# Adding the first feed-forward bias on the tensor engine, and splitting the first query weights on the vector engine

## The chip, the cores and the metric

The kernel runs on one Trainium2 chip, as one program on all 8 cores. Each core takes one of 8 batches; all weights are repeated on every core, and the cores exchange nothing. The time is the device time of the slowest core, in microseconds (us). TensorE (PE) does matrix products into PSUM, which has 8 banks of 128 rows by 512 floats. VectorE (DVE), ScalarE (ACT) and GpSimd (POOL) do element-wise work, and SyncE (SP) issues the loads and stores. Each engine runs its own instruction list in order, and waits at semaphores for the others.

## What is computed

A block of cross attention followed by a feed-forward block, both with residuals:

```python
x = x + xattn(layernorm(x), ctx)     # 16 heads, rms-normed q and k, softmax over 1601 keys
x = x + ffn(layernorm(x))            # per core: x is 256 x 256

def bitlinear158(x, w, b):
    xq = act_quant(rms_norm(x))      # round(x * 127/max|x|) / that scale, per row
    wq = weight_quant(w)             # weights of -1, 0, 1 times one mean
    return xq @ wq.T + b
h = silu(bitlinear158(x, w1, b1))    # 256 -> 1024
h = gelu(h)
h = layer_norm(h, ln_g, ln_b)
return bitlinear158(h, w2, b2)       # 1024 -> 256
```

## The kernel before

The 256 rows of a core are two tiles (t = 0, 1) of 128 rows. Three stages follow one another.

**Head.** x is centred, turned and split into a high half (bfloat16) and a low half (what is left of it). The query weights Wq come in four quarters; a product is made of three partial products, high by high, low by high and high by low. The low half of the first quarter, `wq_lo`, is written by GpSimd (`wq_lower(0)`, L404) as soon as the quarter has landed. In `project` (L1200 to L1204) TensorE first does the four products that need only the high half, then waits for `wq_lo_made`. ScalarE squares the projections (L465).

**Middle.** 104 steps (8 units of two heads, 13 key tiles each) run in a hand-written order: scores on TensorE (L1161 to L1163), exponentials on ScalarE (L524), the low half of the probabilities (L685) and their running sum (L882) on VectorE, the product with the context on TensorE. Projections and other jobs sit between the steps at places listed in `AT`. VectorE's extra work is placed by step number n in its loop, among it the low halves of later weights, `wkT_lower(g)`, `wq_lower(g)` and `wk_lower(g)`; for g = 1 the first two stand at step 4.

**Tail.** It begins when VectorE has added the last attention output to `x_res` (L906). For each tile `ffn_front` (L950 to L957) makes the statistics, the row maximum and the integers `f_q1`; `ffn_scale1` (L967 to L970) makes the scale `f_s1` of the row. For tile 0 VectorE rounds; for tile 1 ScalarE does (`quantise_second`, L564 and L566). These are chains of 128x1 instructions, and `link` puts a semaphore between each and the next; `both` deals out two chains alternately, so that one fills the other's waits. TensorE turns `f_q1` (L1333) and multiplies by w1 into two banks of 512 columns for each tile (`ffn_up`, L1340, 2 matmuls for a bank). Then, bank by bank:

- VectorE: h = bank * `f_s1` + b1 into SBUF (`ffn_hidden_in`, L977)
- ScalarE: tanh(h/2) (L576); VectorE: (tanh + 1) * h (`ffn_silu`, L984); ScalarE: gelu of half of that, with its sum (L582)
- VectorE: the mean (L997, L998); ScalarE: the variance (L588); VectorE: centring by the mean (L1002), a root, y (`ffn_y`, L1015), its maximum (L1017), the second rounding; TensorE: the down product (L1354, L1365); VectorE: the output (L1040)

While it has nothing to do in the tail, TensorE runs matmuls on zeros (`keep_busy`, L1371): 18 before the first turn, 8 after the up products, 14 once `f_y_made[0]` is signalled, 5 between the down products.

Of the kernel before, what the change touches and what calls it, by code (L numbers as in the profile page):

```python
# [23 lines left out]
def xattn_ffn(nc, x, ctx, ctxT, Wq, Wk, WkT, WvT, Wo, gq, gk, w1T_in, b1, ln_g, ln_b, w2T_in, b2, out):  # L24
# [128 lines left out]
    with es:  # L153
# [53 lines left out]
        f_s1, f_s2 = sb("f_s1", [P, QT]), sb("f_s2", [P, QT])  # L207
        f_ms, f_nm = sb("f_ms", [P, QT]), sb("f_nm", [P, QT])
# [37 lines left out]
        def quad(g):  # L246
            return slice(g * W, (g + 1) * W)
# [49 lines left out]
        f_up_done, f_h_made, f_silu, f_gelu = by_tile("f_up_done"), by_tile("f_h_made"), by_tile("f_silu"), by_tile("f_gelu")  # L297
        f_tanh = by_tile("f_tanh")
        f_y_made, f_squared = by_tile("f_y_made"), by_tile("f_squared")
# [3 lines left out]
        x_scale_made, x_scaled = sem("x_scale_made"), sem("x_scaled")  # L303
# [17 lines left out]
        BUSY_BANK = (3, 7)  # L321
        G_BANK = 7
# [51 lines left out]
        def _(pool):  # L374
# [27 lines left out]
            def wq_lower(g):  # L402
                pool.wait_ge(ld_wq[g], 16)
                pool.tensor_tensor(wq_lo[:, :, quad(g)], wq_f[:, :, quad(g)], wq_hi[:, :, quad(g)], ALU.subtract).then_inc(wq_lo_made, 1)  # L404

# [19 lines left out]
            pool.wait_ge(xln_made, QT)  # L425
            wq_lower(0)
# [8 lines left out]
        def _(act):  # L435
# [124 lines left out]
            def quantise_second():  # L560


                act.wait_ge(x_scale_made, 1)
                act.activation(xln[:, 1, :], xln[:, 1, :], ACT.Identity, scale=f_f1[:, 1:2], bias=round_up[:, 0:1]).then_inc(x_scaled, 1)  # L564
                act.wait_ge(x_scaled, 1)
                act.activation(f_q1[:, 1, :], xln[:, 1, :], ACT.Identity, bias=round_down[:, 0:1]).then_inc(f_q1_made[1], 1)  # L566

# [3 lines left out]

            def tanh(t, c):

                act.wait_ge(f_h_made[t], c + 1)
                cols = slice(c * W, (c + 1) * W)
                act.activation(f_b[:, t, cols], f_a[:, t, cols], ACT.Tanh, scale=0.5).then_inc(f_tanh[t], 1)  # L576

            def gelu(t):
                for c in range(FH):
                    act.wait_ge(f_silu[t], c + 1)  # L580
                    cols = slice(c * W, (c + 1) * W)
                    act.activation(f_a[:, t, cols], f_b[:, t, cols], ACT.Gelu, scale=0.5, accum_out=f_sum[:, t, c:c + 1]).then_inc(f_gelu[t], 1)  # L582
# [78 lines left out]
        def _(dve):  # L661
# [282 lines left out]
            def ffn_front(t):  # L944
# [11 lines left out]
                if t:  # L956
                    dve.sem_inc(x_scale_made, 1)  # L957
                else:
                    for ins in quantise(f_q1[:, t, :], xln[:, t, :], xln[:, t, :], f_f1[:, col]):
                        if ins is not None:  # L960
                            ins.then_inc(f_q1_made[t], 1)
                        yield

            def ffn_scale1(t):
# [5 lines left out]
                yield from link(dve.tensor_scalar(f_s1[:, col], f_s1[:, col], 1.0 / 127.0, w_mean[:, 0:1], ALU.mult, ALU.mult))  # L970

            def ffn_hidden_in(t, c):
                dve.wait_ge(f_up_done[t], c + 1)
                if t == 0 and c == 0:
                    dve.wait_ge(ld["bias"], 64)
                cols = slice(c * W, (c + 1) * W)
                dve.scalar_tensor_tensor(out=f_a[:, t, cols], in0=bank[:, UP_BANK[t][c], :], scalar=f_s1[:, t:t + 1], in1=b1_bc[:, cols],  # L977
                                         op0=ALU.mult, op1=ALU.add).then_inc(f_h_made[t], 1)

            def ffn_silu(t, c):  # L980
# [3 lines left out]
                dve.scalar_tensor_tensor(out=f_b[:, t, cols], in0=f_b[:, t, cols], scalar=1.0, in1=f_a[:, t, cols],  # L984
# [82 lines left out]
            def front_and_scale(t):  # L1067

                scale = ffn_scale1(t)
                for i, _ in enumerate(ffn_front(t)):  # L1070
                    if i >= 2:
                        next(scale, None)
                    yield
# [13 lines left out]
            for n in range(STEPS + LAG):  # L1087
# [36 lines left out]
            scale = ffn_scale1(0)  # L1124
            for i, _ in enumerate(ffn_front(0)):
                if i >= 2:
                    next(scale, None)
            whole(both(front_and_scale(1), scale))
            bias2(0)
            bias2(1)  # L1130
            for t in range(QT):
                for c in range(FH):
                    ffn_hidden_in(t, c)
                if t == 0:
                    for c in range(FH):
                        ffn_silu(0, c)
            mean = ffn_mean(0)
            next(mean)
            ffn_silu(1, 0)
            whole(mean)  # L1140
            ffn_silu(1, 1)
# [7 lines left out]
            whole(root)  # L1149
# [8 lines left out]
        def _(pe):  # L1158
# [176 lines left out]

            def ffn_up(t, c):
# [119 lines left out]
```

## Time and profile before

| | us |
|---|---|
| median of 3 runs | 268.56 (268.39 to 271.29) |
| the profiled execution, its own time | 267.85 |
| its span on the slowest core (core 2) | 266.1 |
| spans of the other cores | 263.8 to 265.0 |
| busy on core 2: TensorE, VectorE, ScalarE, GpSimd | 240.5, 226.7, 216.0, 9.1 |

The span runs from the first to the last instruction of a core; the profiled execution's time is 1.75 us longer than the longest span. A row of the timeline gives the start, the duration, the engine, the line and operation, out<-in with the shape, a count where several in a row are merged, and in brackets the idle time of that engine ahead of it and what ended it.

### The profile page before, as it was taken

Reading aid. Unit: us, or ns where it says so; the run is one execution under the profiler, and the core shown is the slowest. Engines: PE = TensorE matmul, PEld = TensorE weight load, DVE = VectorE, ACT = ScalarE, POOL = GpSimd, SP = SyncE. Lnnn points to the kernel's source line nnn. Section 1 sums busy time; section 2 is a strip of 40 time slices with the busy share of each in tenths; the row PEclk is TensorE's granted clock in tenths of the full one; section 3 lists DMA queues with packets and bytes.
Section 4 is the critical chain, followed back from the end, with each engine's and each line's share of the span. In section 5 each row is a group of like instructions: output and inputs, shape, how many; then the busy total and the mean of one; then the engine's idle time right before and its main releaser. Section 6 shows DMA issues by size and latency. Waiting matters only on the chain.

```text
span 266.1 us, 4338 instructions; the slowest of 8 cores (263.8 to 266.1 us)
## 1 busy us (share of the span) xinstructions
PE 240.5 (90%) x1214; PEld 116.8 (44%) x1214; DVE 226.7 (85%) x523; ACT 216.0 (81%) x756; POOL 9.1 (3%) x19
## 2 busy tenths in 40 slices
PE   8597999998999999998999999999999999984193
PEld 2243434444454454444454454455554445431041
DVE  3469599999898678798797899999999988899895
ACT  2297999999879998999779878899799996617763
POOL 2211500000000000000000000000000000000000
PEclk9999999999999999999999999999999999999779
DMA  6999970000000000000000004900000000000001
GB/s 126 289 209 331 293 229 18 2 0 0 2 2 0 0 1 2 0 1 4 0 0 2 1 0 124 340 12 0 0 4 1 0 2 0 0 0 1 0 2 39
DMA packets 5609, 13.58 MB, mean 51 GB/s; under 512 B 399, under 2 KB 2642, under 8 KB 5074
## 3 DMA queue, kind: packets, MB, share of 16 engines
q1 hardware_dynamic: 5582, 13.31, 17.4%
q8 instruction: 10, 0.16, 0.2%
q14 instruction: 13, 0.11, 0.1%
q10 hardware_dynamic: 4, 0.00, 0.0%
HBM read 13.04 MB, written 0.26 MB: 50 GB/s over the span
## 4 chain that ended last, share of the span: by engine, by line
PE 54%; DVE 18%; ACT 16%; issue 6%; DMA 3%; POOL 1%; DVEq 0%; SPq 0%; ACTq 0%; POOLq 0%
PE bank L1161 16%; PE bank L1163 16%; PE bank L1162 15%; ACT squares_out L465 8%; ACT p_f L524 5%; DMA wq_all<-in_Wq 3%; DVE acc L882 3%; PE bank L1323 2%; DVE p_lo L685 2%; PE bank L1249 1%; DVE p_f L1015 1%; DVE f_am L1017 1%; PE bank L1204 1%; DVE p_f L984 1%; DVE p_f L977 1%
## 5 line engine op out<-in xcount | busy, mean ns | idle before, releaser
L524 ACT ACTIVATE p_f<-bank,g_both,rk 128x256 f32<-128x256 f32 (+1 forms) x208 | 108.6, 598 | 18.9 <-PE bank L1163 17.7
L685 DVE TENSOR_TENSOR p_lo<-p_f 128x512 bf16<-128x512 f32 (+1 forms) x97 | 67.6, 698 | 16.0 <-ACT p_f L524 15.0
L465 ACT ACTIVATE squares_out<-bank 128x128 bf16<-128x128 f32 x224 | 60.9, 337 | 1.1 <-PE bank L1204 1.0
L882 DVE TENSOR_TENSOR acc<-acc,p_f 128x512 f32<-128x512 f32 (+1 forms) x88 | 59.9, 681 | 0.9
L465 ACT ACTIVATION_READ_ACCUMULATOR squares_out<-bank 128x1 f32 x224 | 54.6, 270 | 0.0
L1161 PE MATMUL bank<-qp_hi,cT_hi 128*128 128x512 bf16 (+1 forms) x104 | 39.3, 377 | 0.8 <-DVE qp_lo L685 0.8
L1163 PE MATMUL bank<-qp_hi,cT_lo 128*128 128x512 bf16 (+1 forms) x104 | 39.3, 378 | 0.0
L1162 PE MATMUL bank<-qp_lo,cT_hi 128*128 128x512 bf16 (+1 forms) x104 | 39.3, 378 | 0.0
L1161 PE MATMUL bank<-p_f,c_hi 128*128 128x512 bf16 (+1 forms) x97 | 37.6, 388 | 0.7 <-ACT o_f L437 0.5
L1163 PE MATMUL bank<-p_f,c_lo 128*128 128x512 bf16 (+1 forms) x97 | 37.6, 387 | 0.0
L1162 PE MATMUL bank<-p_lo,c_hi 128*128 128x512 bf16 (+1 forms) x97 | 36.6, 377 | 0.0
L1161 PE MATMUL bank<-wk_f,cT_hi 128*128 128x512 bf16 x52 | 20.2, 389 | 3.2 <-DVE wvo_lo L685 1.3
L1163 PE MATMUL bank<-wk_f,cT_lo 128*128 128x512 bf16 x52 | 20.1, 386 | 0.0
L1162 PE MATMUL bank<-wk_lo,cT_hi 128*128 128x512 bf16 x52 | 19.6, 377 | 0.0
L1371 PE MATMUL bank<-zeros,identb 128*128 128x512 bf16 x45 | 12.5, 436 | 7.8 <-DVEq L1016 7.8
L1162 PEld LDWEIGHTS bank<-qp_lo,cT_hi 128*128 128x128 bf16 (+1 forms) x104 | 10.1, 97 | 14.5 <-issue 2.0
L1161 PEld LDWEIGHTS bank<-qp_hi,cT_hi 128*128 128x128 bf16 (+1 forms) x104 | 10.1, 97 | 14.3 <-issue 1.4
L1163 PEld LDWEIGHTS bank<-qp_hi,cT_lo 128*128 128x128 bf16 (+1 forms) x104 | 10.1, 97 | 12.3
L1163 PEld LDWEIGHTS bank<-p_f,c_lo 128*128 128x128 bf16 (+1 forms) x97 | 9.3, 96 | 12.6
L906 DVE SCALAR_TENSOR_TENSOR x_res<-bank,rec,x_res 128x256 f32<-128x256 f32 x32 | 13.9, 476 | 0.6 <-PE bank L1163 0.5
L1161 PEld LDWEIGHTS bank<-p_f,c_hi 128*128 128x128 bf16 (+1 forms) x97 | 9.4, 97 | 10.3 <-ACT o_f L437 1.4
L1162 PEld LDWEIGHTS bank<-p_lo,c_hi 128*128 128x128 bf16 (+1 forms) x97 | 9.4, 97 | 9.0 <-issue 0.3
(188 smaller groups left out, 345.7 us busy)
## 6 DMA issues: line engine op xcount, KB each, us to landing
wq_all<-in_Wq SPq DMA_DIRECT2D x4, 512.0 KB, 13.5
wo_f<-in_Wo SPq DMA_DIRECT2D x1, 2048.0 KB, 17.6
wk_f<-in_Wk SPq DMA_DIRECT2D x4, 256.0 KB, 10.6
wvT<-in_WvT SPq DMA_DIRECT2D x1, 1024.0 KB, 14.8
wq_all<-in_w1T SPq DMA_DIRECT2D x1, 1024.0 KB, 7.1
wq_all<-in_w2T SPq DMA_DIRECT2D x1, 1024.0 KB, 10.1
ctx_f<-in_ctx SPq DMA_DIRECT2D x1, 768.0 KB
wkT_f<-in_WkT SPq DMA_DIRECT2D x1, 768.0 KB, 12.2
```

Of the source, the lines that this page charges most:

```text
L465: ins = act.activation(squares_out[:, n % 2, h], src[:, h], ACT.Square, accum_out=sums[:, j:j + 1])
L524: e = act.activation(p_f[0:rows, t, q], bank[0:rows, s, q], ACT.Exp, scale=rk[0:rows, g, at + j:at + j + 1], bias=guard[0:rows])
L685: dve.tensor_tensor(dst, src, hi, ALU.subtract).then_inc(made, 1)
L882: dve.tensor_tensor(acc[0:rows, u % 2, :], a, p_f[0:rows, t, :], ALU.add).then_inc(added, 1)
L906: ins = dve.scalar_tensor_tensor(out=x_res[:, c % QT, :], in0=bank[:, bank_at(i), j * DIM:(j + 1) * DIM], scalar=rec[:, u % 2, c:c + 1], i ...
L977: dve.scalar_tensor_tensor(out=f_a[:, t, cols], in0=bank[:, UP_BANK[t][c], :], scalar=f_s1[:, t:t + 1], in1=b1_bc[:, cols], op0=ALU.mult, ...
L984: dve.scalar_tensor_tensor(out=f_b[:, t, cols], in0=f_b[:, t, cols], scalar=1.0, in1=f_a[:, t, cols], op0=ALU.add, op1=ALU.mult).then_inc( ...
L1161: pe.matmul(dst, a_hi, b_hi, start=start, stop=False)
L1162: pe.matmul(dst, a_hi, b_lo, start=False, stop=False)
L1163: return pe.matmul(dst, a_lo, b_hi, start=False, stop=stop)
L1323: last = pe.matmul(dst, ctx_f[0:rows, t, :], p_f[0:rows, t, :], start=start, stop=stop)
L1371: pe.matmul(bank[:, b, :], identb[:], zeros[:], start=True, stop=True)
```

## The change

- **Bias by TensorE.** `ffn_scale1` now ends in half the scale, `f_half`, and its reciprocal `f_r1`. TensorE turns `f_r1` (128x1) into a row of 1x128 (`ffn_row`), ScalarE copies it, halved, to `f_row` (`row_made`), and a third matmul on each up bank adds `f_row` (1 row by 128, float32) times b1 (1 row by 512, float32) to it. The bank then holds h divided by the scale.
- **No h.** `ffn_hidden_in` is gone. tanh reads the bank with scale `f_half` (a column of the row scales); silu multiplies by the bank itself; gelu takes scale `f_half`.
- **Both tiles are rounded on VectorE**; `quantise_second` is gone. The front deals two links of the scale chain to each of its own, and the two tiles follow one another instead of overlapping.
- **Order behind it.** On ScalarE the row copy and both tanh of tile 0 come before the turn copy of tile 1. On VectorE the mean of tile 1 comes after y of tile 0, and its centring is waited for before `f_y_made[0]` is signalled.
- **Head.** VectorE makes the low half of Wq's first quarter, after `xlnT_lo`; GpSimd's `wkT_lower(0)` waits for it.
- **Middle.** `wkT_lower(1)` moves from step 4 to step 13.

```diff
-            def wq_lower(g):                                  # on GpSimd
-                pool.wait_ge(ld_wq[g], 16)
-                pool.tensor_tensor(wq_lo[:, :, quad(g)], ...).then_inc(wq_lo_made, 1)
-            pool.wait_ge(xln_made, QT)
-            wq_lower(0)
+            pool.wait_ge(wq_lo_made, 1)
             wkT_lower(0)
...
+            def row_made(t):                                  # ScalarE
+                act.wait_ge(f_r1_turned[t], 1)
+                copy(f_row[0:1, t, :], bank[0:1, ROW_BANK[t], 0:P], scale=0.5).then_inc(f_row_made[t], 1)
             def tanh(t, c):
-                act.wait_ge(f_h_made[t], c + 1)
+                act.wait_ge(f_up_done[t], c + 1)
-                act.activation(f_b[:, t, cols], f_a[:, t, cols], ACT.Tanh, scale=0.5)
+                act.activation(f_b[:, t, cols], bank[:, UP_BANK[t][c], :], ACT.Tanh, scale=f_half[:, t:t + 1])
...
             q1_turned(0)
-            quantise_second()
-            q1_turned(1)
+            row_made(0)
             for c in range(FH):
                 tanh(0, c)
+            q1_turned(1)
+            row_made(1)
             gelu(0)
...
-                yield from link(dve.tensor_scalar(f_s1[:, col], f_s1[:, col], 1.0 / 127.0, w_mean[:, 0:1], ALU.mult, ALU.mult))
+                yield from link(dve.tensor_scalar(f_half[:, col], f_s1[:, col], 0.5 / 127.0, w_mean[:, 0:1], ALU.mult, ALU.mult))
+                yield from link(dve.reciprocal(f_r1[:, col], f_half[:, col]))
+                dve.sem_inc(f_r1_made[t], 1)
...
                 if JOBS[i] == ("x", QT - 1, 0):
+                    wq_lower(0)                                # VectorE
                     cT_lower(0)
...
-                    if n == (4 if g == 1 else B - 10):
+                    if n == (NT if g == 1 else B - 10):
                         wkT_lower(g)
...
+            whole(front_and_scale(0))
+            whole(front_and_scale(1))
+            for c in range(FH):
+                ffn_silu(0, c)
             bias2(0)
             bias2(1)
...
+            whole(ffn_mean(0))
+            for c in range(FH):
+                ffn_silu(1, c)
             whole(ffn_centre(0))
-            whole(both(ffn_root(0), ffn_mean(1)))
-            second, root = ffn_centre(1), ffn_root(1)
+            whole(ffn_root(0))
             y = ffn_y(0)
             next(y)
-            next(second)
-            whole(both(y, chain(second, root)))
+            whole(ffn_mean(1))
+            whole(ffn_centre(1))
+            whole(both(y, ffn_root(1)))
...
+            def ffn_row(t):                                    # TensorE
+                pe.wait_ge(f_r1_made[t], 1)
+                pe.transpose(bank[0:1, ROW_BANK[t], 0:P], f_r1[:, t:t + 1], ident[:]).then_inc(f_r1_turned[t], 1)
             def ffn_up(t, c):
...
+                pe.wait_ge(f_row_made[t], 1)
+                pe.wait_ge(ld["bias"], 64)
+                pe.matmul(bank[:, UP_BANK[t][c], :], f_row[0:1, t, :], b1_bc[0:1, c * W:(c + 1) * W], start=False, stop=True).then_inc(f_up_done[t], 1)
```

VectorE in the head, before, behind the low half of x (`xlnT_lo`); `cT` is the turned context:

```order
L685 TENSOR_TENSOR xlnT_lo<-bank,xlnT_hi 128x2x128 x2
L685 TENSOR_TENSOR cT_lo<-wT,cT_hi 128x640
L685 TENSOR_TENSOR wk_lo<-wk_f 128x512
L715 COPY g_both<-bank 128x2
L787 TENSOR_SCALAR n2q<-n2q,ln_v 128x2 x2
```

The same place now:

```order
L683 TENSOR_TENSOR xlnT_lo<-bank,xlnT_hi 128x2x128 x2
L834 TENSOR_TENSOR wq_lo<-wq_all 128x2x512
L683 TENSOR_TENSOR cT_lo<-wT,cT_hi 128x640
L683 TENSOR_TENSOR wk_lo<-wk_f 128x512
L713 COPY g_both<-bank 128x2
```

One instruction, `wq_lo`, has come in between the low half of x and that of the context.

VectorE at the start of the tail, before; `f_am` is the row maximum, `f_nv`, `f_h` and `f_z` belong to the chain of the scale, `f_q` is the first tile's rounded result:

```order
L952 TENSOR_SCALAR xln<-x_res,f_mv 128x256
L967 TENSOR_SCALAR f_nv<-f_mv 128x1
L953 TENSOR_REDUCE f_am<-xln 128x1
L733 TENSOR_SCALAR f_h<-f_nv 128x1
L954 TENSOR_SCALAR f_f<-f_am 128x1
L734 TENSOR_SCALAR f_z<-f_h 128x1
L955 RECIPROCAL f_f<-f_f 128x1
L735 SCALAR_TENSOR_TENSOR f_h<-f_z,f_nv 128x1
L941 TENSOR_SCALAR xln<-xln,f_f 128x256
L736 SCALAR_TENSOR_TENSOR f_z<-f_h,f_z 128x1
L942 TENSOR_SCALAR f_q<-xln 128x256
L738 SCALAR_TENSOR_TENSOR f_h<-f_z,f_nv 128x1
```

The same place now, from the maximum on:

```order
L951 TENSOR_REDUCE f_am<-xln 128x1
L732 TENSOR_SCALAR f_z<-f_h 128x1
L733 SCALAR_TENSOR_TENSOR f_h<-f_z,f_nv 128x1
L952 TENSOR_SCALAR f_f<-f_am 128x1
L734 SCALAR_TENSOR_TENSOR f_z<-f_h,f_z 128x1
L736 SCALAR_TENSOR_TENSOR f_h<-f_z,f_nv 128x1
L953 RECIPROCAL f_f<-f_f 128x1
L737 SCALAR_TENSOR_TENSOR f_h<-f_h 128x1
L738 SCALAR_TENSOR_TENSOR f_z<-f_h,f_z 128x1
L939 TENSOR_SCALAR xln<-xln,f_f 128x256
L964 TENSOR_SCALAR f_s<-f_am,f_z 128x1
L965 TENSOR_SCALAR f_half<-f_s,w_mean 128x1
```

`f_q` and then `f_r` follow, and only then the second tile's statistics. Ahead of `f_q` stand ten instructions of the scale's chain where five stood.

TensorE at the up products of the first tile, before (with what each waits for):

```order
L1333 MATMUL bank<-identb,f_q 128x128 [waits f_q1_made0]
L1333 MATMUL bank<-identb,f_q 128x128
L1340 MATMUL bank<-wT,f_q1T 128x512 [waits w_ternary,f_q1T_made0]
L1340 MATMUL bank<-wT,f_q1T 128x512
L1340 MATMUL bank<-wT,f_q1T 128x512 [waits w_ternary,f_q1T_made0]
```

The same place now:

```order
L1314 MATMUL bank<-identb,f_q 128x128 [waits f_q1_made0]
L1314 MATMUL bank<-identb,f_q 128x128
L1319 MATMUL bank<-ident,f_r 1x128 [waits f_r1_made0]
L1325 MATMUL bank<-wT,f_q1T 128x512 [waits w_ternary,f_q1T_made0]
L1325 MATMUL bank<-wT,f_q1T 128x512
L1329 MATMUL bank<-b_bc,f_row 128x512 [waits ld_bias,f_row_made0]
L1325 MATMUL bank<-wT,f_q1T 128x512 [waits w_ternary,f_q1T_made0]
```

Each bank has a third matmul, which waits for the row, and the turn of the row stands ahead of the first.

## Rows read from the trace of the kernel before

**Rows 1.** Spans of all cores (two of the eight): us from first to last instruction, clock

```profile
core 1: 264.0 us, clock 0.979
core 2: 266.1 us, clock 0.987
```

**Rows 2.** Page: the chain that ended last, shares of the span by engine

```profile
PE 54%; DVE 18%; ACT 16%; issue 6%; DMA 3%; POOL 1%; DVEq 0%; SPq 0%; ACTq 0%; POOLq 0%
```

**Rows 3.** Timeline of core 2, the head (start, us, engine line operation)

```profile
10.26 1.90 POOL L404 TENSOR_TENSOR wq_lo<-wq_all 128x1024 bf16<-128x1024 f32 x1 [7.67 <-DMA wq_all<-in_Wq]
...
11.88 0.95 DVE L685 TENSOR_TENSOR cT_lo<-wT,cT_hi 128x640 bf16<-128x640 f32 x1 [2.93 <-ACT cT_hi L437]
...
12.21 0.61 PE L1204 MATMUL bank<-wq_lo,xlnT_hi 128*128 128x512 bf16 x2 [0.90 <-POOL wq_lo L404]
...
12.85 0.28 ACT L465 ACTIVATE squares_out<-bank 128x128 bf16<-128x128 f32 x1 [1.00 <-PE bank L1204]
```

**Rows 4.** Timeline of core 1, the same place

```profile
8.40 0.76 DVE L685 TENSOR_TENSOR xlnT_lo<-bank,xlnT_hi 128x256 bf16<-128x256 f32 x2 [2.07 <-ACT xlnT_hi L437]
...
10.13 0.59 PE L1204 MATMUL bank<-wq_lo,xlnT_hi 128*128 128x512 bf16 x2
```

**Rows 5.** Core 2, instructions by line and shape (count, busy us, mean ns)

```profile
L836 DVE TENSOR_TENSOR wq_lo<-wq_all 128x1024 bf16<-128x1024 f32 x3 | 3.7, 1218 | 0.0
...
L977 DVE SCALAR_TENSOR_TENSOR p_f<-bank,f_s,b_bc 128x512 f32<-128x512 f32 x4 | 2.8, 742 | 0.0
```

**Rows 6.** Timeline of core 2, TensorE behind VectorE's step 13

```profile
61.08 0.40 PE L1161 MATMUL bank<-wk_f,cT_hi 128*128 128x512 bf16 x1 [1.32 <-DVE wvo_lo L685]
```

**Rows 7.** Timeline of core 2, the tail up to the second tile's turn

```profile
234.23 0.43 DVE L950 BATCH_NORM_STATS2 f_st<-x_res 128x6 f32<-128x256 f32 x1
...
236.52 0.29 DVE L942 TENSOR_SCALAR f_q<-xln 128x256 bf16<-128x256 f32 x1
...
237.63 1.04 PE L1340 MATMUL bank<-wT,f_q1T 128*128 128x512 bf16 x4 [0.48 <-ACT f_q1T L437]
...
240.19 0.29 PE L1333 MATMUL bank<-identb,f_q 128*128 128x128 bf16 x2 [1.52 <-ACT f_q L566]
```

**Rows 8.** Timeline of core 2, two dependent small instructions on VectorE

```profile
261.08 0.15 DVE L734 TENSOR_SCALAR f_z<-f_h 128x1 int32<-128x1 int32 x1
261.27 0.22 DVE L735 SCALAR_TENSOR_TENSOR f_h<-f_z,f_nv 128x1 f32<-128x1 f32 x1
```

**Rows 9.** Timeline of core 2, TensorE: a float32 product of 512 columns, and the next

```profile
175.59 1.02 PE L1323 MATMUL bank<-p_f,ctx_f 128*128 128x512 f32 x2
176.45 0.38 PE L1161 MATMUL bank<-qp_hi,cT_hi 128*128 128x512 bf16 x1
```

**Rows 10.** Timeline of core 2, the tail from the second tile's tanh on

```profile
244.55 1.29 ACT L576 ACTIVATE p_f<-p_f 128x512 f32<-128x512 f32 x2
...
246.12 0.69 DVE L984 SCALAR_TENSOR_TENSOR p_f<-p_f 128x512 f32<-128x512 f32 x1 [0.15 <-DVE f_nm L998]
...
250.15 1.28 DVE L1015 SCALAR_TENSOR_TENSOR p_f<-p_f,f_z,wk_f 128x1024 f32<-128x1024 f32 x1
251.36 1.28 DVE L1002 SCALAR_TENSOR_TENSOR p_f<-p_f,f_nm,wk_f 128x1024 f32<-128x1024 f32 x1
...
252.55 1.21 DVE L1017 TENSOR_REDUCE f_am<-p_f 128x1 f32<-128x1024 f32 x1
```

**Rows 11.** A stretch of core 2 (us, PE PEld DVE ACT POOL busy, PEclk, DMA)

```profile
238.00:240.00 2.00, 0.67 (x4) 0.10 (x1) 1.78 (x13) 0.97 (x2) 0.00 (x0) 1.00 0.00 0
```

**Rows 12.** Timeline of core 2, TensorE and VectorE around the down products

```profile
251.55 5.31 PE L1371 MATMUL bank<-zeros,identb 128*128 128x512 bf16 x14 [7.83 <-DVEq L1016]
256.72 0.45 PE L1354 MATMUL bank<-identb,f_q 128*128 128x128 bf16 x5
...
261.14 1.07 PE L1365 MATMUL bank<-wT,wk_lo 128*128 128x256 bf16 x8 [0.23 <-ACT wk_lo L437]
...
262.86 0.87 DVE L1040 SCALAR_TENSOR_TENSOR xln<-bank,f_s,x_res 128x256 f32<-128x256 f32 x2
```

More of the change, by code:

```diff
@@ L207, in xattn_ffn @@
         f_s1, f_s2 = sb("f_s1", [P, QT]), sb("f_s2", [P, QT])
+        f_r1, f_half = sb("f_r1", [P, QT]), sb("f_half", [P, QT])
+        f_row = sb("f_row", [1, QT, P])
         f_ms, f_nm = sb("f_ms", [P, QT]), sb("f_nm", [P, QT])
@@ L558, in ternary @@
                     yield
[L560 to L566, printed above, removed]
             def q1_turned(t):
@@ L570, in q1_turned @@
                 copy(f_q1T[:, t].rearrange("p k q -> p (k q)"), bank_bf16(TURN1_BANK[t])[:, 0:KC * P]).then_inc(f_q1T_made[t], 1)
+            def row_made(t):
+                act.wait_ge(f_r1_turned[t], 1)
+                copy(f_row[0:1, t, :], bank[0:1, ROW_BANK[t], 0:P], scale=0.5).then_inc(f_row_made[t], 1)
             def tanh(t, c):
-                act.wait_ge(f_h_made[t], c + 1)
+                act.wait_ge(f_up_done[t], c + 1)
                 cols = slice(c * W, (c + 1) * W)
-                act.activation(f_b[:, t, cols], f_a[:, t, cols], ACT.Tanh, scale=0.5).then_inc(f_tanh[t], 1)
+                act.activation(f_b[:, t, cols], bank[:, UP_BANK[t][c], :], ACT.Tanh, scale=f_half[:, t:t + 1]).then_inc(f_tanh[t], 1)
             def gelu(t):
@@ L581, in gelu @@
                     cols = slice(c * W, (c + 1) * W)
-                    act.activation(f_a[:, t, cols], f_b[:, t, cols], ACT.Gelu, scale=0.5, accum_out=f_sum[:, t, c:c + 1]).then_inc(f_gelu[t], 1)
+                    act.activation(f_a[:, t, cols], f_b[:, t, cols], ACT.Gelu, scale=f_half[:, t:t + 1], accum_out=f_sum[:, t, c:c + 1]).then_inc(f_gelu[t], 1)
             def variance(t):
@@ L955, in ffn_front @@
                 yield from link(dve.reciprocal(f_f1[:, col], f_f1[:, col]))
[L956 to L962, printed above, removed]
+                for ins in quantise(f_q1[:, t, :], xln[:, t, :], xln[:, t, :], f_f1[:, col]):
+                    if ins is not None:
+                        ins.then_inc(f_q1_made[t], 1)
+                    yield
             def ffn_scale1(t):
@@ L983, in ffn_silu @@
                 cols = slice(c * W, (c + 1) * W)
-                dve.scalar_tensor_tensor(out=f_b[:, t, cols], in0=f_b[:, t, cols], scalar=1.0, in1=f_a[:, t, cols],
+                dve.scalar_tensor_tensor(out=f_b[:, t, cols], in0=f_b[:, t, cols], scalar=1.0, in1=bank[:, UP_BANK[t][c], :],
                                          op0=ALU.add, op1=ALU.mult).then_inc(f_silu[t], 1)
@@ L1072, in front_and_scale @@
                         next(scale, None)
+                        next(scale, None)
                     yield
@@ L1339, in ffn_up @@
                 for k in range(KC):
-                    last = pe.matmul(bank[:, UP_BANK[t][c], :], f_q1T[:, t, k, :], w1T[:, k, c * W:(c + 1) * W], start=(k == 0), stop=(k == KC - 1))
-                last.then_inc(f_up_done[t], 1)
+                    pe.matmul(bank[:, UP_BANK[t][c], :], f_q1T[:, t, k, :], w1T[:, k, c * W:(c + 1) * W], start=(k == 0), stop=False)
+                pe.wait_ge(f_row_made[t], 1)
+                pe.wait_ge(ld["bias"], 64)
+                pe.matmul(bank[:, UP_BANK[t][c], :], f_row[0:1, t, :], b1_bc[0:1, c * W:(c + 1) * W], start=False, stop=True).then_inc(f_up_done[t], 1)
             def ffn_turn2(t):
-                if t == 1:
-                    pe.wait_ge(f_h_made[0], FH)
+                pe.wait_ge(f_silu[t], FH)
                 for k in range(FC):
@@ L1400, in _ @@
                 ffn_turn1(t)
+                ffn_row(t)
                 for c in range(FH):
```

32 lines of the change are left out of this document (3 added, 29 removed).

## The prediction

> **What bounds the kernel now.** I read the spans of the cores first, then the page's chain of waits, then the timeline at the three places that the edits touch. The spans differ by 2.1 us [rows 1], and core 2 is the slowest. The chain is more than half TensorE [rows 2]: the middle, from about 68 us to the last attention output, is paced by matmuls, and no edit shortens it. What can move the time is what comes before that (the head) and after it (the tail), where TensorE waits for others.
>
> In the head of core 2 the first quarter of Wq lands at 10.26; GpSimd then needs 1.90 for its low half, and TensorE, which has done its four high products, stands idle for 0.90 before the two low products at 12.21. ScalarE's first squares wait for those [rows 3]. On core 1 the quarter had come earlier, and the same two products start at 10.13 without a wait [rows 4]. The difference of 2.08 here and of 2.1 in the spans [rows 1] tells me that a delay in the head is carried to the end whole.
>
> In the tail the reader is to see a relay. VectorE makes tile 0's integers by 236.81, TensorE's up products start at 237.63, and tile 1's turn starts at 240.19 [rows 7]; from there the work goes bank by bank through h, tanh, silu and gelu. The second tile's last silu starts at 246.12, y of tile 0 at 250.15, tile 1's centring at 251.36 and the maximum at 252.55 [rows 10]. The sum is made against the profiled execution, 267.85; the median, 268.56, is 0.71 more, which I add at the end.
>
> **The change part by part.**
>
> *Head.* The same instruction on VectorE, for the other quarters, takes 1.22 [rows 5] against 1.90: `wq_lo` is there 0.68 earlier, which is less than the 0.90 that TensorE idles, so it takes all of it. VectorE is idle for 2.93 before the context's low half at 11.88 [rows 3], and 10.26 + 1.22 ends at 11.48: nothing behind it is late. GpSimd's `wkT_lower(0)` now waits for `wq_lo_made`, which comes earlier than its own work before. Term: -0.68. Bounds: -0.90, the whole idle time, and +0.2, on a core like core 1: there `xlnT_lo` holds VectorE until 9.16, so `wq_lo` would end near 10.35, where TensorE wanted it at 10.13 [rows 4].
>
> *Middle.* `wkT_lower(1)` has 512 columns, half of the 1.22 instruction, so about 0.6. Taken from step 4 it returns at step 13, and TensorE waits for VectorE just behind that (1.32 at 61.08) [rows 6]. VectorE carries a backlog through all these steps, so its work up to 61.08 is the same sum in another order: 0. Bounds: 0 to +0.6, if the time that comes free at step 4 ends in a wait for an exponential, so that step 13 pays alone.
>
> *First tile's front.* Ahead of `f_q` stand five more links of the scale chain. Dependent links follow at 0.19, or some 0.25 behind the longer kind (0.22 long, with the same 0.04 to the next) [rows 8]: five cost 0.95 to 1.25, and I take 1.1. So tile 0's integers are ready at 237.9 instead of 236.81, and `f_r1` 0.1 later. Tile 1 begins only then: with the same 3.7 that tile 0 needs (234.23 to 237.9) its integers are ready at 241.7, and TensorE starts its turn 1.5 later than the 240.19 of before [rows 7].
>
> *Up products.* From tile 0's integers to its first up product pass 0.82 (236.81 to 237.63) [rows 7]; `ffn_row` and the row's copy lie beside the turn and TensorE's first two products of the bank. A bank was two products of 0.22 (four in 1.04, less an overhang of 0.16). The bias adds a float32 product of 512 columns. The nearest row has one of 128 rows: 0.86 until the next starts, and 1.02 until it ends [rows 9]. This one has a single row, for which the trace has no price; the bounds are 0.22, a plain product, and 0.86. It is nearest to the float32 row, as the columns and the type are the same, and I take 0.86. A bank then takes 1.30: tile 0's are done at 237.9 + 0.82 + 2.6 = 241.3, tile 1's, with 0.1 for ScalarE still in tile 0's tanh, at 241.7 + 0.9 + 2.6 + 0.16 = 245.4.
>
> *tanh and silu.* Four passes for h fall away, 0.74 each [rows 5], 3.0 of VectorE's time. Their place is taken by waiting: the last tanh ends at 245.4 + 0.65 = 246.05 (the old one at 244.55 + 1.29 = 245.84), and the last silu starts at 246.1, where it was at 246.12 [rows 10]. It waited 0.15 for the mean then; the mean is earlier now and hidden. From a bank the silu should take the 0.74 of the old reader of that bank, not 0.69: +0.05. So the gain on h is given back entirely by the float32 products and the later front. Tile 0's passes, the first-half gelus and the two additions of b2 lie in VectorE's waiting time.
>
> *Means and y.* The root of tile 0 is no longer held for tile 1's gelu, so y should start about 0.4 before 250.15. But tile 1's mean, two links, now stands behind y, and the centring starts near the old 251.36; the maximum now waits until it has ended, 0.1 later than 252.55 [rows 10]. Sum of the tail: +0.05 + 0.1 = +0.15.
>
> *A queue behind that.* `f_y_made[0]` is now signalled after the centring, at 252.7 instead of 251.5, and TensorE's fourteen zero products wait for it. They took 5.31, against 14 x 0.22 = 3.1 at full speed, and ended just before the turn at 256.72 [rows 12]. From 252.7 they would end between 255.8 and 258.0, so the first turn and what follows it on ScalarE come up to 1.2 late. The cover is VectorE's last chain: the output of tile 1 runs from about 263.3 (262.86 and half of 0.87), and its product ends at 262.21 [rows 12], which leaves 1.1. I price it at 0; without that cover it costs 1.2.
>
> *The clock under the up products.* Before, TensorE paused for 1.52 ahead of 240.19 [rows 7], and the granted clock of that stretch is 1.00, the 2.4 GHz level [rows 11]. The new pauses here are shorter (236.8 to 237.9), and there is more work between them, so the sum stands at full speed. The Trainium skill ("TensorE: Matmul & The Clock Gate", Part 1) has the lower clock as the default state, released by activity. By the row the sum gets nothing for it; by the rule, if the pause cost the clock, what the second rival below says.
>
> *Sum.* -0.68 + 0.15 = -0.53: 267.85 becomes 267.3, and the median 268.0.
>
> **The rivals.**
>
> *No head gain (0.17).* If in the timed runs the slowest core is one whose quarter of Wq lands early, only the losses are left: 268.56 + 0.15, or + 0.35 with core 1's 0.2, so 268.7 to 268.9. For it speaks that core 1 does not wait [rows 4]; against it that the slowest core is the one that waits, as a late quarter is what makes a core slow [rows 1, 3].
>
> *Half clock under the up products (0.05); this one is slower.* At 1.2 GHz a bank takes 2.6. Tile 0's end at 243.9, tile 1's at 243.9 + 0.82 + 5.2 + 0.16 = 250.1, 4.7 later than in the sum: 268.0 + 4.7 = 272.7. It decides for slower by over 1% when three of the four banks run so (3 x 1.3 = 3.9, where 2.7 + 0.5 are needed). The pause of 1.52 at clock 1.00 speaks against it [rows 7, 11].
>
> *A wait in the place of the old one (0.13).* The late `f_y_made[0]` is not covered (+1.2), or step 13 pays its 0.6: 268.6 to 269.2. For it speaks that the covers are thin, 1.1 and a balance of VectorE and ScalarE.
>
> *The tail gains (0.13).* If the one-row product takes 0.22 and not 0.86, tile 1's two banks are 1.3 sooner, and silu, the root, y and the second gelu move up with them: 268.0 - 1.2 = 266.8; at half that, 267.4. Against it speaks that type and columns set the price in the nearest row [rows 9].
>
> **How the numbers follow.** The forecast case has 0.47, 267.6 to 268.4 by itself. What is left, 0.05, is for what I don't see, and I halve it over both sides. The range from 266.8 to 269.3 takes in all cases but half clock and the unseen. A measurement of this kernel can tell about 1% from no change, 2.7 us: no case but half clock is outside. Chances: faster 0.04, within 1% 0.88, slower 0.08.
>
> **What would show it.** Right: TensorE's idle time before its first low products falls from 0.90 to near 0.2 on core 2's like, and ScalarE's first squares come 0.7 sooner after the landing of the quarter; four float32 products of about 0.86 in the up stage; VectorE waiting there for tanh, with the last silu some 12 us behind the last attention output, as before. Wrong: idle time on TensorE grown behind VectorE's step 13; a granted clock of 0.5 between the first up product and the last; a one-row product far from 0.86; the last output waiting for the down product. The forecast falls if the last silu comes more than 1 us earlier or later, counted from the tail's start, than before.

## The result and the profile after

The changed kernel takes 272.86 us (median of 20 runs, 271.09 to 275.17) against 268.91 for the kernel before in the same comparison (20 runs): 1.0161 times as long, 95% interval [1.014, 1.0182]. It is slower by over 1%, by 4.3 us, where 268.0 was forecast, within 266.8 to 269.3, and 0.08 was given to slower. The ratio leaves out slow executions, which occur with either kernel (before, up to 301.15), so its 4.3 us differ from the 3.95 between the medians.

The profiled execution is no outlier: every core but one has a span of 269.2 or more, where all but the slowest had 263.8 to 265.0 before. The fastest and the slowest of its cores:

```profile
core 0: 267.1 us, clock 0.974
...
core 6: 270.3 us, clock 0.956
```

On the page of the slowest, core 6, TensorE has gained busy time (251.8 us, where the slowest core had 240.5 before), and the granted clock is low in one stretch near the end, slices 36 to 38 of 40, or about 236 to 257 us (the first row below). In the chain of waits TensorE has 63% where it had 54% [rows 2], and the bias products, L1329, have an entry of their own with 3% of the span (the last two rows):

```profile
PEclk9999999999999999999999999999999999955569
...
PE 63%; ACT 18%; DVE 11%; issue 4%; DMA 3%; SPq 0%; DVEq 0%; ACTq 0%
PE bank L1142 17%; PE bank L1144 16%; PE bank L1143 16%; ACT squares_out L463 8%; ACT p_f L522 6%; PE bank L1329 3%; DMA wq_all<-in_Wq 3%; PE bank L1304 2%; PE bank L1356 2%; PE bank L1230 2%; DVE p_lo L683 1%; PE bank L1325 1%; DVE p_f L991 1%; PE bank L1185 1%; PE bank L1182 1%
```

**The head did what it was to do.** Timeline of core 6: VectorE's low half of the first quarter, TensorE's first high product, and the two low products.

```profile
8.92 1.23 DVE L834 TENSOR_TENSOR wq_lo<-wq_all 128x1024 bf16<-128x1024 f32 x1 [0.49 <-DMA wq_all<-in_Wq]
...
9.03 0.39 PE L1181 MATMUL bank<-wq_all,xlnT_hi 128*128 128x512 bf16 x1 [1.16 <-DMA wq_all<-in_Wq]
...
10.20 0.61 PE L1185 MATMUL bank<-wq_lo,xlnT_hi 128*128 128x512 bf16 x2
```

From the quarter's landing to the low products pass 1.3 (8.92 to 10.20), where core 2 needed 1.95 before (10.26 to 12.21) [rows 3].

**The middle is unchanged.** From the first low product to the first tile's statistics (L950, now L948) the eight cores took 222.0 to 222.2 before, and 222.1 to 222.2 now.

**The tail has grown.** From those statistics to the end of the span it was 31.8 to 32.0 on every core; now it is 35.7 (core 0) to 37.9 (cores 6 and 7). Timeline of core 6, where the tail starts at 232.42, with its main stations:

```profile
232.42 0.43 DVE L948 BATCH_NORM_STATS2 f_st<-x_res 128x6 f32<-128x256 f32 x1
...
235.73 0.28 DVE L940 TENSOR_SCALAR f_q<-xln 128x256 bf16<-128x256 f32 x1
...
236.83 0.60 PE L1325 MATMUL bank<-wT,f_q1T 128*128 128x512 bf16 x2 [0.36 <-ACT f_q1T L435]
...
237.36 1.71 PE L1329 MATMUL bank<-b_bc,f_row 1*128 1x512 f32 x2
...
239.00 1.03 PE L1325 MATMUL bank<-wT,f_q1T 128*128 128x512 bf16 x2
...
239.97 2.07 PE L1329 MATMUL bank<-b_bc,f_row 1*128 1x512 f32 x2
...
241.97 0.39 PE L1314 MATMUL bank<-identb,f_q 128*128 128x128 bf16 x2
...
247.02 2.07 PE L1329 MATMUL bank<-b_bc,f_row 1*128 1x512 f32 x2
...
249.85 0.69 DVE L973 SCALAR_TENSOR_TENSOR p_f<-p_f,bank 128x512 f32<-128x512 f32 x1 [2.28 <-ACT p_f L573]
...
256.55 5.70 PE L1356 MATMUL bank<-zeros,identb 128*128 128x512 bf16 x14 [3.93 <-DVEq L1005]
...
259.55 1.15 ACT L599 ACTIVATE f_q<-p_f,round_down 128x1024 bf16<-128x1024 f32 x1
...
262.09 0.61 PE L1341 MATMUL bank<-identb,f_q 128*128 128x128 bf16 x8
...
267.61 0.48 DVE L1029 SCALAR_TENSOR_TENSOR xln<-bank,f_s,x_res 128x256 f32<-128x256 f32 x1 [0.23 <-PE bank L1350]
```

The reader is to see four things, counted from the tail's start. The first tile's integers end at 3.6, as worked out (3.67 in the prediction). The second tile's turn starts at 9.55 instead of the forecast 7.5, because TensorE is still in the first tile's bias products. The last silu starts at 17.4, where it was 11.9 before [rows 10] and forecast. And the fourteen zero products now end only as the turn starts at 262.09, 1.4 after its rounded data were there (259.55 + 1.15), so the second output waits for the down product: the cover of 1.1 is used up on this core.

The granted clock under it, core 6 by windows (columns as in [rows 11]; the clock is the third number from the end):

```profile
236.00:238.00 2.00, 1.57 (x6) 0.60 (x7) 1.72 (x10) 0.53 (x2) 0.00 (x0) 0.94 0.01 4
...
240.00:242.00 2.00, 2.00 (x4) 0.50 (x4) 0.69 (x1) 0.00 (x0) 0.00 (x0) 0.50 0.00 0
...
246.00:248.00 2.00, 2.00 (x4) 0.63 (x4) 0.69 (x1) 0.69 (x1) 0.00 (x0) 0.50 0.00 0
```

In the last two TensorE is busy for 2.00 of 2.00 us, and the clock is 0.50, the 1.2 GHz level. Between the two tiles it waits once, for 0.52. On core 0, where it fell latest after the tail's start, one bias product stands at each level:

```profile
236.35 1.12 PE L1329 MATMUL bank<-b_bc,f_row 1*128 1x512 f32 x2
237.40 0.61 PE L1325 MATMUL bank<-wT,f_q1T 128*128 128x512 bf16 x2
...
238.99 0.29 PE L1314 MATMUL bank<-identb,f_q 128*128 128x128 bf16 x2
...
241.07 2.07 PE L1329 MATMUL bank<-b_bc,f_row 1*128 1x512 f32 x2
...
243.08 1.03 PE L1325 MATMUL bank<-wT,f_q1T 128*128 128x512 bf16 x2
```

At full clock the next product starts 1.05 after it (the prediction took 0.86), at half clock 2.0. A bank is 0.54 + 1.05 = 1.59 at the one and 0.97 + 2.0 = 2.97 at the other.

**What the prediction had not looked at.** It read the clock of core 2 alone, and only from 238 to 240 us [rows 11], which is 3.8 to 5.8 after that core's tail start and ends before the second tile's turn. Of the kernel before, core 3 shows this (windows first, then TensorE's timeline at the same place):

```profile
238.00:240.00 2.00, 1.52 (x6) 0.53 (x7) 1.97 (x5) 0.77 (x2) 0.00 (x0) 0.69 0.01 4
240.00:242.00 2.00, 2.00 (x6) 0.74 (x5) 1.96 (x4) 1.88 (x5) 0.00 (x0) 0.50 0.00 0
242.00:244.00 2.00, 1.18 (x5) 0.32 (x3) 1.85 (x6) 1.75 (x5) 0.00 (x0) 0.96 0.00 0
```

```profile
237.97 0.28 PE L1333 MATMUL bank<-identb,f_q 128*128 128x128 bf16 x2 [1.52 <-ACT f_q L566]
238.73 1.89 PE L1340 MATMUL bank<-wT,f_q1T 128*128 128x512 bf16 x4 [0.48 <-ACT f_q1T L437]
240.41 2.76 PE L1371 MATMUL bank<-zeros,identb 128*128 128x512 bf16 x8
```

So the clock fell in the tail before the change too, on six of the eight cores, between 6.7 and 7.7 us after the tail's start (on core 0 only as the up products ended); cores 2 and 4 kept it through the up products. It cost little there: on core 3 the second tile's four products took 1.89 instead of 1.04, and the clock came back while the zero products ran behind them, or as these ended. In the changed kernel it falls on all eight, 5.3 to 8.3 us after the start, at about the same place, but it does not come back through the 6 to 11 us of up and bias products that follow; it is still at 0.50 when they end. On cores 3, 5 and 6 the eight zero products behind them, 3.6 us long, do not bring it back either; there it returns under the next fourteen, 27 to 29 us after the start.

### The profile page after: what moved, and what is told of

Same layout as the page of the kernel before. It is cut to its first block, busy times and chain, and to the rows that moved or that the text cites. A ratio compares the mean times of both kernels' runs of the same rounds, so it can differ in the third digit from the quotient of the medians.

```text
span 270.3 us, 4360 instructions; the slowest of 8 cores (267.1 to 270.3 us)
## 1 busy us (share of the span) xinstructions
PE 251.8 (93%) x1224; PEld 118.8 (44%) x1224; DVE 227.4 (84%) x524; ACT 215.7 (80%) x756; POOL 7.2 (3%) x18
## 4 chain that ended last, share of the span: by engine, by line
PE 63%; ACT 18%; DVE 11%; issue 4%; DMA 3%; SPq 0%; DVEq 0%; ACTq 0%
PE bank L1142 17%; PE bank L1144 16%; PE bank L1143 16%; ACT squares_out L463 8%; ACT p_f L522 6%; PE bank L1329 3%; DMA wq_all<-in_Wq 3%; PE bank L1304 2%; PE bank L1356 2%; PE bank L1230 2%; DVE p_lo L683 1%; PE bank L1325 1%; DVE p_f L991 1%; PE bank L1185 1%; PE bank L1182 1%
## 5 line engine op out<-in xcount | busy, mean ns | idle before, releaser
L1356 PE MATMUL bank<-zeros,identb 128*128 128x512 bf16 x45 | 14.6, 490 | 3.9 <-DVEq L1005 3.9
L1143 PEld LDWEIGHTS bank<-qp_lo,cT_hi 128*128 128x128 bf16 (+1 forms) x104 | 10.1, 97 | 14.5 <-issue 2.0
L1144 PEld LDWEIGHTS bank<-p_f,c_lo 128*128 128x128 bf16 (+1 forms) x97 | 9.3, 96 | 12.6
## 6 DMA issues: line engine op xcount, KB each, us to landing
wo_f<-in_Wo SPq DMA_DIRECT2D x1, 2048.0 KB, 18.1
```

What stands on the lines that cost most here:

```text
L1143: pe.matmul(dst, a_hi, b_lo, start=False, stop=False)
L1144: return pe.matmul(dst, a_lo, b_hi, start=False, stop=stop)
L1356: pe.matmul(bank[:, b, :], identb[:], zeros[:], start=True, stop=True)
```

## The experiments

Two theories were set against each other. *Rows* (theory R in the expectations): while TensorE spends its time in products of one row, the clock falls and does not come back, however busy the engine is. *Pause* (theory P): the 1.07 us without work ahead of the first turn cost the clock. In what follows "tail" is the span less the start of the first tile's statistics, and "last silu" is where the second tile's last silu ends, counted from that start: 12.6 before, 16.2 to 18.1 now.

**128 rows instead of one.** Row 0 is the row as it was, the other 127 are zeros.

```diff
-        f_row = sb("f_row", [1, QT, P])
+        f_row = sb("f_row", [P, QT, P])                    # zeroed by VectorE at the program's start
-                pe.matmul(bank[...], f_row[0:1, t, :], b1_bc[0:1, c * W:(c + 1) * W], ...)
+                pe.matmul(bank[...], f_row[:, t, :], b1_bc[:, c * W:(c + 1) * W], ...)
```

> The bias products of the changed kernel with 128 rows of weights instead of one (row 0 is the row as before, the other 127 are zeros): same count, same type, same columns, same result. Theory R (one-row products keep the clock down): in the changed kernel TensorE is busy without a gap from the first up product to the last, and yet its granted clock is 0.50 until the zero products run; with 128 rows the clock is at 1.00 there or comes back soon, a bank takes 1.6 us instead of 3.0, the tail (from the first tile's statistics to the end) falls from 35.7-38.0 to about 32.8, and the time from 272.9 to 268.2-269.0. Theory P (the pause of 1.07 us ahead of the first turn costs the clock, whatever products follow): clock 0.50 as before, tail 36-38, time 272.5-273.

Measured: 268.36 against 268.99, ratio 0.9999 [0.997, 1.0029]: the whole loss is gone. Timeline and windows of its core 0:

```profile
239.18 0.28 PE L1317 MATMUL bank<-identb,f_q 128*128 128x128 bf16 x2 [1.07 <-DVE f_q L942]
...
239.94 0.60 PE L1328 MATMUL bank<-wT,f_q1T 128*128 128x512 bf16 x2 [0.37 <-ACT f_q1T L436]
...
240.39 1.02 PE L1332 MATMUL bank<-b_bc,f_row 128*128 128x512 f32 x2
...
241.24 0.59 PE L1328 MATMUL bank<-wT,f_q1T 128*128 128x512 bf16 x2
...
242.99 0.28 PE L1317 MATMUL bank<-identb,f_q 128*128 128x128 bf16 x2 [0.30 <-DVE f_q L942]
```

```profile
240.00:242.00 2.00, 2.00 (x7) 1.01 (x8) 1.84 (x12) 0.59 (x2) 0.00 (x0) 1.00 0.01 4
...
244.00:246.00 2.00, 2.00 (x8) 1.02 (x7) 1.43 (x5) 1.98 (x5) 0.00 (x0) 1.00 0.04 8
```

The clock stays at 1.00 through the up and bias products of all four banks, on every core; it first falls 15.4 us after the tail's start or later, while TensorE has nothing to do. The pause of 1.07 ahead of the first turn is still there (first row), so with 128-row products it does not cost the clock. A bank takes 1.30 (239.94 to 241.24), where 1.6 was expected: with 128 rows the same float32 product costs 0.85 until the next starts, with one row 1.05; the two up products beside it take 0.45 here and 0.54 there. The last silu ends at 12.43 and the tail is 32.0 to 32.4. *Rows* holds.

**Filling the pause.** The number of zero products at the tail's start goes from 18 to 23.

```diff
-    BUSY = (18, 8, 14, 5)
+    BUSY = (23, 8, 14, 5)
```

> The changed kernel with 23 zero products instead of 18 at the start of the tail, so that TensorE does not pause ahead of the first turn. Theory R (one-row products): the clock falls all the same during the bias products, the tail stays at 36-38 us, the time at 272.5-273. Theory P (the pause): the clock stays at 1.00 through the up products, tail about 32.8, time 268.2-269.0.

Measured: 272.30 against 268.99, 1.0145 [1.0085, 1.0205] (4 runs). On core 6 the zero products now reach to the turn (first two rows), and the clock falls all the same (windows):

```profile
230.21 5.13 PE L1356 MATMUL bank<-zeros,identb 128*128 128x512 bf16 x22
235.32 0.28 PE L1314 MATMUL bank<-identb,f_q 128*128 128x128 bf16 x2
```

```profile
238.00:240.00 2.00, 1.66 (x7) 0.45 (x5) 1.76 (x8) 1.10 (x3) 0.00 (x0) 1.00 0.00 0
240.00:242.00 2.00, 1.61 (x4) 0.41 (x4) 1.45 (x4) 1.88 (x7) 0.00 (x0) 0.83 0.03 8
242.00:244.00 2.00, 2.00 (x4) 0.60 (x4) 0.83 (x3) 0.69 (x1) 0.00 (x0) 0.50 0.00 0
```

It falls 7.4 to 9.7 us after the tail's start instead of 5.3 to 8.3, and the tail is 35.2 to 36.4. The pause has a part in when the clock falls, not in whether it does: *pause* is out as the main cause. Between the two profiled executions it is 1.5 us of the median core's tail (37.2 and 35.7).

**No bias products.** They are left out, with b1; the row and its copy stay.

> The changed kernel without the four bias products (b1 is left out of the computation); the row, its turn and its copy stay. It prices them in all. Theory R: the clock behaves as before the change (where it falls, it comes back with the zero products); a bank takes 0.5, the second tile's last silu ends some 11 us after the tail's start instead of 17.5, the tail is 30.3-30.8, the time 266.2-267. Theory P: clock 0.50 from the first up product on, banks of 1.0, last silu some 12 us after the start, tail about 31.5, time 267.3-268.

Measured: 267.67, 0.9963 [0.9936, 0.999]; last silu 11.8, tail 31.3 to 31.9. On all eight cores the clock fell around the second tile's turn or up products (5.9 to 8.8 us after the tail's start), as it did before the change on six, and it came back while the zero products ran, or as they ended. The tail was expected at 30.3 to 30.8. The gain is smaller than expected, for two reasons that the trace shows: ScalarE's gelu of the first tile then stands ahead of the second tanh, and on four cores the second output waits for the down product. So against no bias at all, the 128-row products cost 0.7 at the last silu, and the one-row products 4.4 to 6.4.

**The head alone**, in the kernel before:

```diff
-            pool.wait_ge(xln_made, QT)
-            wq_lower(0)                                   # GpSimd
+            pool.wait_ge(wq_lo_made, 1)
...
                 if JOBS[i] == ("x", QT - 1, 0):
+                    wq_lower(0)                                # VectorE
                     cT_lower(0)
```

> The kernel before with the head's edit alone (low half of Wq's first quarter on VectorE). On cores whose quarter lands late TensorE's low products should come 1.17 us after its first high product instead of 1.95, on cores whose quarter lands early 1.17 instead of 0.92. If this reaches the end: 268.1-268.5 against 268.9, as the slowest core is mostly one of the late ones. The rival, that the slowest core is then another one: 268.7-269.1.

Measured: 268.70, 0.9995 [0.9964, 1.0025]. In the trace the low products follow 1.13 to 1.17 after the first high product on all eight cores, as expected; before it was 1.95 on the four even ones and 0.92 on the odd ones. In the time a gain of 0.7 lies within the interval, and so does none.

**One-row products in the kernel before.** One behind each of its up banks, into a bank that nobody reads.

```diff
                 last.then_inc(f_up_done[t], 1)
+                pe.wait_ge(ld["bias"], 64)
+                pe.matmul(bank[:, 5, :], ident[0:1, :], b1_bc[0:1, c * W:(c + 1) * W], start=True, stop=True)
```

> The kernel before, with nothing changed but one float32 product of one row by 512 columns added behind each of its four up banks, into a bank that nobody reads. Theory R (one-row products keep the clock down): the clock falls to 0.50 and stays there until the zero products, the second tile's turn starts 6.6 to 8.0 us after the tail's start instead of 5.97, its last silu ends at 14 to 15.5 instead of 12.58, the time is 270.5 to 272 against 268.9. The rival, that something else in the changed kernel holds the clock down: each added product costs 1.05, the last silu ends where it did, time 268.8-269.2.

Measured: 269.28 against 269.16, 1.0016 [0.9979, 1.0054]: the time of the rival, with the clock of *rows*. Timeline and windows of core 3:

```profile
245.09 2.07 PE L1343 MATMUL bank<-b_bc,ident 1*128 1x512 f32 x2
247.09 3.59 PE L1373 MATMUL bank<-zeros,identb 128*128 128x512 bf16 x8
```

```profile
239.00:240.00 1.00, 1.00 (x4) 0.36 (x4) 0.86 (x5) 0.84 (x2) 0.00 (x0) 1.00 0.00 0
...
243.00:244.00 1.00, 1.00 (x2) 0.00 (x0) 1.00 (x2) 1.00 (x3) 0.00 (x0) 0.50 0.00 0
```

The clock falls on all eight cores, and comes back only in or behind the zero products. What I had priced wrongly is who waits: nothing reads these products, the last of them stands ahead of nothing that h needs, and VectorE is busy with the first tile until 9.6 us after the start anyway. The last silu ends where it did on three cores, and up to 1.6 later (14.2) on the others. A low clock costs time only where a product on it is waited for; in the changed kernel every bias product is.

**One row in bfloat16**, one record where the float32 product shows two:

```diff
-        f_row = sb("f_row", [1, QT, P])
+        f_row = sb("f_row", [1, QT, P], BF16)
-... b1_bc[0:1, c * W:(c + 1) * W] ...
+... uppers(b1_bc[:])[0:1, c * W:(c + 1) * W] ...
```

> The changed kernel with the bias products in bfloat16, still one row by 512 columns (the row and b1 are cut to bfloat16). Theory: it is the time spent in one-row products that counts, and one pass of 0.22-0.27 is short: a bank takes 0.8, the clock goes as in the kernel before, the last silu ends 11.8-12.1 us after the tail's start, tail 31.4-32.0, time 267.4-268.2. Rival: any one-row product keeps the clock down: 0.50 until the zero products, banks of 1.5, last silu at 13-13.5, tail 33, time 269-269.5.

Measured: 269.01, 0.9981 [0.9944, 1.0018]; last silu 12.4 to 12.9, between the two expectations. At full clock the next product starts 0.33 after it. The clock falls on all cores, but TensorE has long pauses here (on core 1 1.07 ahead of the first turn and 1.02 ahead of the second), as in the kernel without bias: this run does not tell the row from the pauses.

**The order of VectorE behind the second silu, as before the change**, on the 128-row version:

```diff
-            whole(ffn_root(0))
+            root = ffn_root(0)
+            for _ in range(3):
+                next(root)
+            whole(both(root, ffn_mean(1)))
+            second, root = ffn_centre(1), ffn_root(1)
             y = ffn_y(0)
             next(y)
-            whole(ffn_mean(1))
-            whole(ffn_centre(1))
-            whole(both(y, ffn_root(1)))
+            next(second)
+            whole(both(y, chain(second, root)))
+            whole(root)
```

> The changed kernel with 128-row bias products, and with the order of VectorE behind the second silu as it was before the change: the second tile's mean dealt into the first tile's root, its centring interleaved with y, so that y is signalled before the centring has ended. Theory (the change of this order costs 0.5): the first maximum starts 17.9 us after the tail's start instead of 18.48, the fourteen zero products 1.2 sooner, and no output waits for the down product any more; tail 31.4-31.6 against 32.0-32.4, time 0.5 below the version with 128 rows alone. Rival: the order is worth nothing, as the root then waits for gelu as it did before: tail 32.0.

Measured: 268.18 against 269.16, 0.995 [0.9913, 0.9987]. Timeline of core 1, whose tail starts at 232.19:

```profile
248.90 4.88 PE L1363 MATMUL bank<-zeros,identb 128*128 128x512 bf16 x14 [4.01 <-DVEq L1007]
...
254.16 0.61 PE L1348 MATMUL bank<-identb,f_q 128*128 128x128 bf16 x8 [0.37 <-ACT f_q L601]
...
260.20 0.88 DVE L1031 SCALAR_TENSOR_TENSOR xln<-bank,f_s,x_res 128x256 f32<-128x256 f32 x2
```

The zero products start 16.7 after the tail's start (18.4 with 128 rows alone), the turn waits on this core for ScalarE again (on four others still for the zero products, by up to 0.7, which no output waits for), and the outputs start at 28.0 instead of 28.8: this order was worth 0.8 of the tail.

**The fronts dealt out as before, too.**

```diff
-            whole(front_and_scale(0))
-            whole(front_and_scale(1))
+            scale = ffn_scale1(0)
+            for i, _ in enumerate(ffn_front(0)):
+                if i >= 2:
+                    next(scale, None)
+            whole(both(front_and_scale(1), scale))             # one link of the scale to each of the front's
```

> As the version with 128 rows and the old order, and with the fronts of the two tiles dealt out as before the change (one link of the scale chain to each of the front's, the rest of the first tile's scale in the second tile's front). The first tile's integers should end 2.6 us after the tail's start instead of 3.6, the second's at 5.9 instead of 7.4, the last silu at 11.4-11.7 instead of 12.43; tail 30.5-30.9, time 267.0-267.5. Rival: the up products start sooner but the row comes no sooner, and ScalarE's gelu of the first tile stands ahead of the second tanh: last silu at 12.2, no gain over the version before it.

Measured: 269.25, 1.0001 [0.9963, 1.0039]. The integers come as expected (2.6 and 5.4), but the row comes later, and its turn stands on TensorE ahead of the up products. TensorE pauses for 1.73, and on five cores the clock falls behind that pause. The last silu ends at 13.0 on the three cores whose clock held, and at 14.5 to 14.7 on the five others; both expectations were lower. Core 3, one of the five:

```profile
237.53 0.27 PE L1328 MATMUL bank<-ident,f_r 128*1 128x128 f32 x1 [1.73 <-DVEq L969]
```

```profile
238.00:240.00 2.00, 2.00 (x4) 0.65 (x3) 1.29 (x7) 0.16 (x1) 0.00 (x0) 0.54 0.01 4
240.00:242.00 2.00, 2.00 (x5) 0.92 (x4) 0.69 (x1) 0.69 (x1) 0.00 (x0) 0.60 0.00 0
242.00:244.00 2.00, 1.17 (x7) 0.63 (x6) 0.95 (x3) 1.68 (x5) 0.00 (x0) 1.00 0.00 0
```

This is the best single look at the cause: the clock fell, and it came back 8.3 to 9.6 us after the tail's start while 128-row up and bias products ran, in the same place where the one-row products of the changed kernel kept it at 0.50 for 10 us and more. It also shows what that stretch at a low clock costs here, with the same products on all cores: 1.5 to 1.7 at the last silu.

**Two versions put together.** The first is the 128-row version with the old order, its row tile zeroed by GpSimd. The second also has the old fronts, with the row's turn behind both banks' up products.

> As the version with 128 rows and the old order of VectorE behind the second silu, with the zeros of the row's tile written by GpSimd instead of VectorE: in the version before it VectorE stood idle for 0.33 us ahead of its conversion of the context (released by nothing the profile shows), and the stretch from TensorE's first low product to the tail was 222.5-222.8 instead of 222.0-222.3. Expected: 222.0-222.3 again, tail 31.2-31.6, time 267.6-268.0, 1.0 below the kernel before. Rival: the 0.3 have another cause and stay.

> As the one before, with the fronts dealt out as before the change, and on TensorE the turn of the row put behind the up products of both banks instead of ahead of them (in the earlier try TensorE waited 1.73 us for the row ahead of the up products, and on five cores the clock fell in that pause). Expected: the first tile's up products 3.4 us after the tail's start instead of 4.4, the last silu at 11.4-11.9 instead of 12.43, tail 30.4-30.9, time 266.8-267.3. Rival: the pauses around the row cost the clock again on most cores, last silu at 13 or more, time 268.5 or more.

Measured: the first 267.88 against 268.65, 0.9972 [0.9938, 1.0007], tail 31.2 to 31.3, the stretch before it 222.0 to 222.2 again. The second 268.09, 0.9992 [0.9963, 1.0021]: its clock held on all cores through the up products, against the rival, but the row and its copy now wait behind the up products and behind ScalarE's tanh, and the last silu ends at 13.4. Repaired, the change thus ends at or slightly below the kernel before: 0.3% and 0.5% below it in two comparisons of nearly the same kernel (with the old order behind the second silu), of which one interval lies below 1.

## Why the prediction was wrong

**The step that failed is the clock under the up products**: "the granted clock of that stretch is 1.00 ... The new pauses here are shorter (236.8 to 237.9), and there is more work between them, so the sum stands at full speed." Two things were wrong in it. The row was read on one core of eight and ended too early: on six others the clock fell 1 to 2 us later in the tail than that row reaches, most of them under the second tile's up products. And "more work" was counted as time busy, where the added work is products of one row; with them the clock went down and stayed down, with 128 rows it did not. The Trainium skill ("TensorE: Matmul & The Clock Gate", Part 1) has the gate follow how busy the engine has lately been. Here the trace disagrees: by the profile TensorE is busy for 2.00 of 2.00 us at 0.50 on core 6, and the measurement decides.

**The rival at half clock had 0.05 and 272.7**; measured was 272.86. Its arithmetic (banks of 2.6, the tail 4.7 longer) was near the 2.97 and the 5.4 of the median core, but the mechanism it named, a pause that costs the clock, is not the one that the runs showed: with the pause filled it still came to 272.3. That the time fits so well is in part luck: the rival had all four banks at half clock with a bias product of 1.7, where the clock fell only during the first bank or later and the product took 2.0.

**The price of a bias product** was mis-sized: 1.05 at full clock, where 0.22 and 0.86 were its bounds and 0.86 was taken. One row was not cheaper than 128, it was dearer by 0.2. The Trainium skill ("TensorE: Matmul & The Clock Gate", Why this matters for your kernels) says that one product over 32 rows takes as long as one over 128. No run here has 32 rows; with one row nothing was shorter.

**The head term**, -0.68, is there in the trace: 1.95 has become 1.17 on the cores that waited, and 0.92 has become 1.17 on those that did not, so -0.78 and +0.25, the latter a little past its bound of +0.2. Alone it could not be told from nothing in the time.

**The middle at 0** held: 222.0 to 222.2 on both sides.

**The rest of the tail came out at its sum once the clock held, in part by luck.** With 128 rows, whose bank takes the 1.30 of the sum, the last silu ends 0.15 sooner than before, the maximum is 0.15 later and the outputs start at 28.79 instead of 28.63: +0.16, where the sum said +0.15. Two misses cancel in it: the sum had the silu 0.05 later, and only 0.1 for the order behind it.

**The queue behind `f_y_made[0]`** was priced at 0 with a cover of 1.1. The cover was as thin as stated: on cores 6 and 7 of the changed kernel, and on one core with 128 rows, the second output waited for the down product. And the new order of mean, y and centring, priced at 0.1, costs 0.8 against the old one on the same tail (28.79 and 28.01).

Of the 5.4 by which the median core's tail has grown (31.8 to 37.2), 5.1 are gone with 128 rows (32.1). No run separates what the clock took from what the dearer products took at full speed, but the rows allow an estimate. On core 0 of the changed kernel, whose clock held through the first tile, the second turn starts 7.59 after the tail's start, with 128 rows 7.46; two more banks at 1.59 instead of 1.30 would add 0.58. That is some 0.7 for the dearer products at full clock, and the larger part, some 4.4, for the clock and what waits behind it. Whether it is the row of weights or the row of b1 that matters stays open.

## What to carry to other kernels

A bias added by a product of one row was no small product here: it cost more than a full float32 product, and it kept TensorE's clock down for everything behind it while the engine looked busy. Try the same product with the other rows filled with zeros, and look at the granted clock of the stretch on every core, before and after, to the end of the stretch. Before a pause or a low clock is priced, ask which product in it is waited for.

## What the runs showed that was not expected

- TensorE at a granted clock of 0.50 for some 10 us in which it was busy but for one wait of 0.5, and at 1.00 in the same stretch with the same products filled up with rows of zeros.
- A float32 product of 512 columns with one row: 1.05 until the next starts, with 128 rows 0.85.
- With one more instruction on VectorE at the program's start, the memset of the row's tile, the middle took 0.3 to 0.6 longer (on one core 1.6). In these traces every core shows a gap ahead of a conversion of the context that nothing in the profile releases; core 6 of the version with the old order:

```profile
21.79 0.49 DVE L692 CAST cT_hi<-wT 128x640 bf16<-128x640 f32 x1 [0.33 <-issue]
```

With the memset on GpSimd the gap is gone (core 6: 20.79, right behind the instruction before it), and the middle is 222.0 to 222.2 instead of 222.5 to 222.8. What the gap is, I did not find out.
